# Weights prepared inside the attention block, three embedding slots and a later backward scan

## The edit

The block `prepare_weights` is gone. Its work stands in the attention block: the q, k, v and output weights in the first iteration (it = -3), the feed-forward weights in the next two (it = -2 and -1), with the float weights kept in the part of `resid` that late sequences fill. The two large loads are issued by ACT, the others by SP. The embedding has three slots of one tile each, in place of one of two tiles and one of one; `q1T` moves from slot 13 to 14, and ACT's centring of tokens is spread over steps 5, 6 and 7. The backward scan goes from step 1 to step 2 (the third). GpSimd adds the bias and multiplies the first tile of the norm ahead of adding the scans. Cut to its core:

```diff
     (8, "back2", OUTPUT),
-    (9, "tok01", EMBED),
+    (9, "tok0", EMBED),
     (10, "kT", PROJECT),
-    (11, "tok2", EMBED),
+    (11, "tok1", EMBED),
     (12, "q0T", PROJECT),
-    (13, "q1T", PROJECT),
+    (13, "tok2", EMBED),
+    (14, "q1T", PROJECT),
     (16, "shift0", MAXIMA),
...
+        rows = lambda t0, n: resid[:, t0:t0 + n, :].rearrange("p t e -> p (t e)")
+        down_b = rows(LATE + 32, 4).bitcast(BF16).rearrange("p (j e) -> p j e", j=NJ)
+        gu_b = rows(LATE + 24, 8).bitcast(BF16).rearrange("p (h n) -> p h n", h=HALVES)
+        down_f = rows(LATE + 16, 8).rearrange("p (j e) -> p j e", j=NJ)
+        gu_f = rows(LATE, 16).rearrange("p (h n) -> p h n", h=HALVES)
+        qkv_f = rows(LATE - 4, 4).rearrange("p (h n) -> p h n", h=HALVES)
+        wo_f = rows(LATE - 6, 2).rearrange("p (h n) -> p h n", h=HALVES)
+        ones = rows(LATE - 7, 1)[:, 0:128]
...
                     load_shift(0, m, 1 - parity)
-
+                if isinstance(it, int) and it == -EMBED:
+                    sp.dma_start(w.tokw[:, :], tokw_t).then_inc(vectors_loaded, 16)
+                    sp.dma_start(w.vec[:, :], vectors.broadcast_to((P, vectors.shape[1]))).then_inc(vectors_loaded, 16)
+                    sp.dma_start(w.qk_bias[:, :], qk_bias).then_inc(vectors_loaded, 16)
+
+            sp.dma_start(qkv_f, qkv_t.rearrange("(h p) n -> p h n", p=128)).then_inc(small_loaded, 16)
+            sp.dma_start(wo_f, wo_t.rearrange("(h p) n -> p h n", p=128)).then_inc(small_loaded, 16)
             run_iterations(sp, iteration)
 
...
-                if name in ("tok01", "tok2"):
-                    if name == "tok01":
+                if name.startswith("tok"):
+                    t = int(name[3])
+                    if t == 0:
                         pe.wait_ge(average_ready, b + 1)
-                    for i, t in enumerate((0, 1) if name == "tok01" else (2,)):
-                        last = nc.tensor.matmul(work_ps[0:P, E * i:E * (i + 1)], average[:, tile_cols(t)], w.tokw[:, :],
-                                                start=True, stop=True)
...
             def iteration(it, parity):
                 s, m = it + SCORES, it + MAXIMA
+                if isinstance(it, int) and it == -EMBED:
+                    pe.wait_ge(constants_set, CONSTANTS)
+                    pe.wait_ge(small_sums, 4)
+                    nc.tensor.matmul(maxima_ps[:, 0, 0:4], ones, sums[:, 0:4], start=True, stop=True).then_inc(small_total, 1)
+                    pe.wait_ge(vectors_loaded, 48)
+                if isinstance(it, int) and it == -PROJECT:
+                    pe.wait_ge(big_sums, 3)
+                    nc.tensor.matmul(maxima_ps[:, 1, 0:3], ones, sums[:, 4:7], start=True, stop=True).then_inc(big_total, 1)
+                    pe.wait_ge(small_set, 1)
+                if isinstance(it, int) and it == -MAXIMA:
+                    pe.wait_ge(big_scaled, 1)
                 for n in range(STEPS):
                     slot(2 * n, it)
...
-                (6, 0): [(centre_tokens, 0, EMBED)],
-                (6, 1): [(copy_heads, 1, SCORES)],
-                (7, 0): [(centre_tokens, 1, EMBED), (centre_tokens, 2, EMBED)],
+                (5, 1): [(centre_tokens, 0, EMBED)],
+                (6, 1): [(copy_heads, 1, SCORES), (centre_tokens, 1, EMBED)],
+                (7, 1): [(centre_tokens, 2, EMBED)],
...
+            def total_halves(i, load):
+                act.wait_ge(big_loaded[load], 16)
+                for h in range(2):
+                    n = source[i].shape[1] // 2
+                    at = 2 * (i - WU) + h
+                    nc.scalar.activation(ternary[i][:, h * n:(h + 1) * n, :], source[i][:, h * n:(h + 1) * n, :], ACT.Abs,
+                                         accum_out=half_sums[:, at:at + 1]).then_inc(big_halves, 1)
+
+            def make_ternary(i):
+                act.wait_ge(big_rounded, i - WG + 1)
+                nc.scalar.activation(ternary[i], source[i], ACT.Copy, bias=-MAGIC).then_inc(big_done, 1)
+
             def iteration(it, parity):
+                if isinstance(it, int) and it == -PROJECT:
+                    total_halves(WU, 0)
+                    total_halves(WD, 1)
+                    act.wait_ge(small_set, 1)
+                    act.wait_ge(vectors_loaded, 48)
+                if isinstance(it, int) and it == -MAXIMA:
+                    make_ternary(WG)
+                    make_ternary(WU)
+                    make_ternary(WD)
+                    act.wait_ge(big_done, 3)
+                    act.dma_start(gu_scratch, gu_b).then_inc(big_saved, 16)
+                    act.dma_start(down_scratch, down_b).then_inc(big_saved, 16)
                 for n in range(STEPS):
...
+            act.dma_start(gu_f, gu_t.rearrange("(h p) n -> p h n", p=128)).then_inc(big_loaded[0], 16)
+            act.dma_start(down_f, down_t.rearrange("(h p) n -> p h n", p=128)).then_inc(big_loaded[1], 16)
             run_iterations(act, iteration)
...
             def embed(name, d):
 
...
             def embed(name, d):
...
+                t = int(name[3])
+                if t == 0 and (not isinstance(d, int) or d > 0):
                     dve.wait_ge(h_centred_ready, d * TILES)
                 dve.wait_ge(filled[name], d + 1)
-                for i, t in enumerate((0, 1) if name == "tok01" else (2,)):
-                    last = nc.vector.scalar_tensor_tensor(
-                        out=resid_tile(d, t).rearrange("p a e -> p (a e)"), in0=work_ps[0:P, E * i:E * (i + 1)],
-                        scalar=ALPHA / 2, in1=vec("tok_b"), op0=ALU.mult, op1=ALU.add, accum_out=h_sum[:, t:t + 1])
-                last.then_inc(emptied[name], 1)
+                nc.vector.scalar_tensor_tensor(
+                    out=resid_tile(d, t).rearrange("p a e -> p (a e)"), in0=work_ps[0:P, 0:E],
+                    scalar=ALPHA / 2, in1=vec("tok_b"), op0=ALU.mult, op1=ALU.add, accum_out=h_sum[:, t:t + 1])\
+                    .then_inc(emptied[name], 1)
...
             extras = {
                 (0, 1): [(scan, 0, EMBED)],
-                (1, 3): [(scan, 1, EMBED)],
+                (2, 3): [(scan, 1, EMBED)],
...
+            def total_small():
+                dve.wait_ge(small_loaded, 32)
+                for i in SMALL:
+                    total_of(i, small_sums)
+
+            def scale_small():
+                dve.wait_ge(small_total, 1)
+                for i in SMALL:
...
+                                                   ALU.mult, ALU.max)
...
+                dve.wait_ge(small_step, 2)
+                for i in SMALL:
+                    last = nc.vector.tensor_scalar(source[i], source[i], inverse[:, i:i + 1], 1.0, ALU.mult, ALU.min)
+                last.then_inc(small_step, 1)
...
+                for i in SMALL:
+                    last = nc.vector.tensor_scalar(source[i], source[i], -1.0, MAGIC, ALU.max, ALU.add)
...
+                for i in SMALL:
+                    last = nc.vector.tensor_scalar(ternary[i], source[i], -MAGIC, None, ALU.add)
+                last.then_inc(small_set, 1)
+                dve.wait_ge(small_set, 1)
...
+            def total_big():
+                dve.wait_ge(big_loaded[0], 16)
+                total_of(WG, big_sums)
+                dve.wait_ge(big_halves, 4)
+                nc.vector.tensor_tensor(sums[:, WU:WD + 1], half_sums[:, 0:4:2], half_sums[:, 1:4:2], ALU.add)\
+                    .then_inc(big_sums, 2)
+
+            def round_big():
+                dve.wait_ge(big_total, 1)
+                for i in BIG:
...
+                last.then_inc(big_scaled, 1)
...
+                dve.wait_ge(big_scaled, 2)
+                for i in BIG:
+                    nc.vector.tensor_scalar(source[i], source[i], inverse[:, i:i + 1], 1.0, ALU.mult, ALU.min)\
+                        .then_inc(big_clipped, 1)
+                    dve.wait_ge(big_clipped, i - WG + 1)
+                    nc.vector.tensor_scalar(source[i], source[i], -1.0, MAGIC, ALU.max, ALU.add).then_inc(big_rounded, 1)
...
             def iteration(it, parity):
+                if isinstance(it, int) and it == -EMBED:
+                    dve.wait_ge(constants_set, CONSTANTS)
+                    total_small()
+                if isinstance(it, int) and it == -PROJECT:
+                    total_big()
+                    round_big()
+                if isinstance(it, int) and it == 0:
+                    dve.wait_ge(big_saved, 32)
                 for n in range(STEPS):
+                    if isinstance(it, int) and it == -EMBED and n == 2:
+                        scale_small()
+                        dve.wait_ge(vectors_loaded, 48)
...
@@ -981,17 +1001,22 @@
 
             def iteration(it, parity):
                 o, s, m, c, d = it + OUTPUT, it + SCORES, it + MAXIMA, it + PROJECT, it + EMBED
+                if isinstance(it, int) and it == -MAXIMA:
+                    wait_alone(pool, vectors_loaded, 48, passed)
+                    wait_alone(pool, small_set, 1, passed)
```

(134 more changed lines are left out.)

## The computation

```python
fwd, bwd = ewma_scan(x, 0.1), ewma_scan(x[::-1], 0.1)[::-1]     # along time
h = 0.5 * (fwd + bwd) @ W.T + b                                 # 128 -> 256
xn = rmsnorm(layernorm(h)); quantise each token of xn to 8 bits
q, k, v = xq @ ternary(wq, wk, wv).T + bias                     # 16 query heads, 8 key heads, d = 16
out = layernorm(softmax(q k' / 4) v) * g + b
h = h + quantise(rmsnorm(out)) @ ternary(wo).T + bo
z = layernorm(h)
h = h + quantise(silu(gate(z)) * up(z)) @ ternary(w_down).T     # inner size 1024
# ternary(w): s = mean |w|; clip(round(w / s), -1, 1) * s, one s for a whole matrix
```

## Baseline

| of before | value |
|---|---|
| median of the runs | 1854.07 us |
| the profiled execution's own time | 1854.88 us |
| its span in the trace | 1852.7 us, granted clock 0.979 |
| busy share of the span | PE 87%, DVE 83%, ACT 72%, POOL 53% |
| span 600 to 1000 us (ten iterations): busy | PE 372.9, DVE 351.1, ACT 318.8, POOL 247.2 us |
| there, PE's weight load L526 waits for DVE's maxima L717 | 103.1 us, 198 times |
| there, DVE's maxima L717 wait for PE | 24.5 us, 63 times |
| one maximum L717, one exponential L592 | 541 ns, 791 ns |
| one embedding readout L743 (DVE), one bias addition L979 (POOL) | 417 ns, 1815 ns |
| ACT's four sums of absolute values L209, at 12.16 us | 1.06, 1.04, 1.06, 1.04 us |
| ACT's three ternary copies L215, at 22.30 us | 1.91 us each |
| DVE's weight loops L248, L252, L256 | 27.09 to 30.9 us |
| first `PROJECT` of a sequence: PE transposes at 52.71, next embedding at 61.28 us | 8.57 us |

### One profiled run, no edit

The page is one execution under the profiler, slowest core; times in us unless marked ns, Lnnn a source line. Parts: engine busy times, 40 slices in busy tenths (PEclk is TensorE's granted clock), DMA queues, the critical chain, the costliest instruction groups (busy, mean ns, idle before and its releaser), DMA issues. The chain is left out here.

```text
span 1852.7 us, 38395 instructions
## 1 busy us (share of the span) xinstructions
PE 1607.2 (87%) x10466; PEld 936.1 (51%) x10466; DVE 1540.0 (83%) x3718; ACT 1342.0 (72%) x2701; POOL 982.8 (53%) x1678
## 2 busy tenths in 40 slices
PE   0489999999999999999999999999974888888887
PEld 0144455555455554445555445554432666666665
DVE  4378888888888888888888888888834999999997
ACT  2248877878777787787787787787674777767675
POOL 1335656666566656565656665665433444444443
PEclk9989999999999999999999999999996999999999
DMA  3223332333332333333333333233200010101011
GB/s 142 79 81 94 104 94 81 95 96 93 93 103 81 93 99 89 93 100 89 92 98 83 93 98 98 81 93 96 78 2 34 26 33 25 33 25 33 25 33 34
DMA packets 115014, 139.57 MB, mean 75 GB/s; under 512 B 8581, under 2 KB 101349, under 8 KB 114466
## 3 DMA queue, kind: packets, MB, share of 16 engines
q1 hardware_dynamic: 114978, 139.15, 26.9%
HBM read 68.81 MB, written 70.31 MB: 75 GB/s over the span
## 5 line engine op out<-in xcount | busy, mean ns | idle before, releaser
L717 DVE TENSOR_REDUCE maxima<-maxima_ps 125x1 f32<-125x375 f32 x1536 | 793.3, 541 | 111.4 <-PE maxima_ps L526 103.2
L592 ACT ACTIVATE probs<-scores_ps 125x750 f32<-125x750 f32 x768 | 589.8, 791 | 62.8 <-PE scores_ps L543 59.2
L526 PE MATMUL maxima_ps<-k_stack,q_stack 96*125 96x375 bf16 x1536 | 539.8, 357 | 80.4 <-DVE maxima L717 62.8
L526 PEld LDWEIGHTS maxima_ps<-k_stack,q_stack 96*125 96x125 bf16 x1536 | 207.8, 136 | 453.7 <-DVE maxima L717 342.2
L543 PE MATMUL scores_ps<-q_stack,k_stack 99*125 99x375 bf16 x1536 | 375.6, 326 | 2.0 <-ACT probs L592 1.7
L559 PE MATMUL heads_ps<-probs,values 125*32 125x375 f32 x3072 | 324.6, 495 | 0.0
L543 PEld LDWEIGHTS scores_ps<-q_stack,k_stack 99*125 99x125 bf16 x1536 | 209.4, 138 | 32.2 <-ACT probs L592 7.0
L1323 POOL TENSOR_SCALAR f_product_ints<-f_product,f_product_small 125x1024 f32<-125x1024 f32 x96 | 108.1, 1126 | 214.8 <-DVE f_product_small L1261 210.7
L1125 PE MATMUL gate_up_ps<-f_gu,f_x_ints_t 128*125 128x512 bf16 x768 | 183.6, 382 | 1.2 <-DVE f_product L1246 0.6
L1246 DVE SCALAR_TENSOR_TENSOR f_product<-gate_up_ps,f_gate_up_scale,f_silu 125x512 f32<-125x512 f32 x192 | 135.5, 745 | 18.8 <-ACT f_silu L1188 16.4
L1195 ACT ACTIVATE f_product_t<-turned_ps 128x1000 bf16<-128x1000 f32 x96 | 95.9, 999 | 54.6 <-PE turned_ps L1136 54.6
(11 more groups left out here) (131 smaller groups left out, 2645.9 us busy)
## 6 DMA issues: line engine op xcount, KB each, us to landing
q_stack<-q_scratch SPq DMA_DIRECT2D x64, 562.5 KB, 4.7
q_scratch<-parts SPq DMA_DIRECT2D x64, 281.2 KB, 3.2
k_stack<-k_scratch SPq DMA_DIRECT2D x64, 281.2 KB, 5.2
q_scratch<-parts SPq DMA_DIRECT2D x64, 187.5 KB, 3.8
out<-f_result SPq DMA_DIRECT2D x32, 375.0 KB
k_scratch<-parts SPq DMA_DIRECT2D x32, 281.2 KB, 3.1
x_sb<-x SPq DMA_DIRECT2D x32, 187.5 KB, 4.8
k_scratch<-parts SPq DMA_DIRECT2D x32, 187.5 KB, 3.8
```

What stands on the lines that cost most here:

```text
L526: nc.tensor.matmul(maxima_ps[0:P, u % 2, 0:T], q_stack[parity][0:ROWS, head, tile_cols(t)], k_stack[parity][0:ROWS, head // 2, :], start=T ...
L592: nc.scalar.activation(probs[:, n % TILES, 2 * k:2 * k + 2, :], scores_ps[0:P, k, :, 0:T], ACT.Exp, scale=float(D) ** -0.5).then_inc(probs ...
L717: nc.vector.tensor_reduce(maxima[:, t, head:head + 1], maxima_ps[0:P, u % 2, 0:T], axis=AX.X, op=ALU.max)\
```

## On the chip

The kernel now needs 0.52% more time.

After the change the kernel takes 1865.58 us (median of 4 runs, 1864.11 to 1867.0), beside 1854.88 us before (median of 4 runs, one more than in the table above). The ratio is 1.0052, with a 95% interval of 1.0035 to 1.007: slower by half a per cent. The profiled execution of after took 1864.11 us, with a span of 1862.2 us and a granted clock of 0.980.

What follows compares the result with a forecast made beforehand. The loop was taken as bound by the hand-over between PE and DVE's maxima, the start by attention waiting for the weights. Gains of 14.5 us at the start and 5 us in the loop gave 1834 us, 8 in 10 between 1819 and 1846.

Steps and rivals of the forecast that it cites:

- the sum: Start of the kernel: load of x 30 us earlier, less costs of 5, 5, 3.5 and 2 us, leaves 14.5 us.
- the small weights: Start, ahead of the first backward scan: their loops and scales stay there and take about 5 us.
- loads that compete: Start: the loads now compete with each other, costing about 2 us.
- ACT's four sums: Start: with their readouts they hold up the first transposes of tokens, costing 5 us.
- The last cost: Start: DVE's rounding of the large weights holds up the second sequence's scans; PROJECT covers most, about 3.5 us stay.
- The loop's gain from the scan's place: Loop: backward scan leaves a crowded step for maxima waiting 0.4 us; with sooner-freed bank, 0.15 us an iteration, 5 in all.
- One-tile slots free the bank sooner: Loop, embedding: one-tile slots free the bank sooner, part of the 0.15 us gained an iteration.
- GpSimd's order: Loop: GpSimd's sum of the scans comes about 3 us later, still some 1.5 us ahead of its matmul.
- The way to a slower kernel that the prediction named: Loop: scans' sum too late for its slot, about 1 us lost an iteration, about 1871 us; slower by over 0.2%: 0.06.

## Afterwards

### Why the prediction was wrong

It forecast 1834 us and a faster kernel: 14.5 us won at the start and 5 us in the loop. Measured were 1865.58 us, 0.52% slower. The main cause is the new place of the backward scan. With that scan alone put back into the second step the kernel took 1842.11 us, 0.9938 of before (0.9917 to 0.9958), where the change as it was stands at 1.0052. An iteration of the loop took 40.70 us with the change and 40.09 us with the scan put back, at the full clock in both.

- **The start: the sum near, two of its costs wrong.** The preparation no longer stands ahead of the attention, and the sum gave 14.5 us. With the weights alone moved, the first score matmul came 15.8 us earlier and the feed-forward block 13.4 us earlier; the medians differ by 10.5 us, so by the times the gain was smaller than forecast. In the trace after the change the first score matmul came 16.4 us earlier, but not by the terms of the sum. The load of x went out 30.5 us earlier, as forecast (30). From it to the first backward scan 7 us more were forecast, 5 for the small weights and 2 for loads that compete; it was 12 us more (18.1 against 6.1 us), as DVE waited for the small weights until 11.28 us. The load of the q, k and v weights took 7.9 us to land, 3.8 us before; the 2 us had no measurement behind them, and no run separates what the loads cost. Then 5 us were forecast for ACT's four sums in front of the first transposes of tokens; they held these up by 1.4 us at most, and from the scan to the transposes it was 14.2 us against 14.4 us before, nothing more. That the two errors nearly cancel is luck. The last cost was nearly right: DVE rounded the large weights from 34.76 to 42.2 us, mostly under the first projection, and from the transposes to the first score matmul it was 2.3 us more (3.5 were forecast).
- **The loop's gain from the scan's place: wrong, and this step decided it.** The prediction said that the scan (1.25 us) would leave a crowded step and stand before maxima that wait 0.4 us for PE, so that the loop would gain 0.15 us an iteration. The loop lost 0.96 us an iteration instead, 39.74 to 40.70 us. The scan grew to 1.52 us, because GpSimd's multiply of the norm's first tile now starts in the same moment; the prediction put the cost of meeting GpSimd at nothing. With that multiply moved behind the sum of the scans and nothing else, the scan took 0.99 us and an iteration 40.17 us: 0.53 of the 0.96 us. The late place without the meeting costs 0.08 us more (40.17 against 40.09 us with the scan put back). The remaining 0.35 us (40.09 against 39.74 us with the weights alone moved) are nearly all the slots.
- **What the scan's delay did further on.** Counted from the forward scan, the score matmuls of the next step began 0.5 us later (12.30 against 11.81 us). The half-size first embedding matmul won 0.4 us back on PE, but the norm's squares on ACT and its power on GpSimd stayed late, and DVE waited 0.81 us for them ahead of the norm's first scaling (0.20 us before), in the step just after that gain. That the wait is a result of the scan is read from the order of the trace, not isolated.
- **The slots: wrong sign in the loop.** "One-tile slots free the bank sooner" holds at the start, where they bring the fourth scan 5 to 6 us earlier, but in the loop three slots in place of two cost 0.3 us an iteration (40.05 against 39.74 us, weights moved and scan in its old place in both). Which part of the slots costs it, the third readout or the order around it, was not separated. The two cancel: 1842.77 us with three slots, 1844.12 us with two.
- **GpSimd's order: right that it is harmless by itself.** With the scan back in the second step and GpSimd's bias addition and first multiply still ahead of the sum of the scans, the kernel took 1842.11 us; with GpSimd's order put back too it took 1842.77 us. The way to a slower kernel that the prediction named, a sum of the scans too late for its slot, did not happen: in the trace after the change the sum ended at 643.62 us and its matmul began at 645.85 us.
- **What the sum left out: the clock.** An interval in which the granted clock falls to its lower level is about 1.6 us longer; the profiled runs have 3 of them after the change, 8 with the multiply moved. In these runs that hides half of what the shorter scan gives. With the multiply moved the kernel still took 1.0025 of before, while with the scan put back it took 0.9938. By the traces the 13.9 us between them are 2 us of the start, 0.08 us an iteration (2 us), 8 us of lowered clock and 1 us at the end. So, in time, the meeting with the multiply is only part of what the late place costs; with the scan late and short, the clock fell more often (8 intervals, and every second one with GpSimd's whole order put back). Why was not settled; no run separates it. The change as it was and the kernel with the scan put back have 3 such intervals each, and there the comparison is free of the clock: of 22.1 us between them where the feed-forward block begins, 17 are the length of the iteration.

The evidence was in the profile of before. The scan took 1.02 and 1.25 us in turn, and GpSimd's addition of the value bias took 1.63 us in the loop and 1.00 us at the start: both were signs that the two engines delay each other. The prediction read only DVE's own timeline around the new place, and not GpSimd's.

The Trainium skill, page "SBUF — State Buffer", section "SBUF: two separate sides", says that a DVE operation with two inputs in SBUF and a GpSimd operation that reads SBUF take one shared port pair as an exclusive lock, that whichever starts first keeps it, and that the other waits. The traces agree. The scan reads two operands in SBUF and takes 0.99 us alone. When it began with 0.73 us of the multiply still to run, it took 0.53 us more; with 0.46, 0.38 and 0.24 us of GpSimd's subtraction still to run, it took 0.26, 0.17 and 0.04 us more, and the operation of GpSimd kept its length each time. When the addition of the value bias began with 0.83 us of the scan still to run, the addition took 0.64 us more. So the second to start is the one that pays, by 0.2 us less than what the first had left.

### What to carry to other kernels

Before an operation of DVE is moved to another step, read GpSimd's timeline at the new place too: the same scan cost 0.99, 1.16 or 1.52 us by what GpSimd still had running when it began, and in each meeting the operation that began second paid. A meeting should fall on the engine that has time to spare. A gain at the start is paid once and a loss in a loop each time: here 17 us once against 0.96 us twenty-eight times. When one change bundles several edits, time each alone; here the one that moves a single line of a table decides the sign.

### What the runs showed of the hardware

- DVE's scan (two inputs in SBUF) and GpSimd's two-input operations delay each other, and the one that starts second pays. The scan takes 0.99 us alone, 1.52 us when it begins with a GpSimd multiply of 0.73 us, and 1.02 to 1.25 us when it begins with 0.23 to 0.46 us of a GpSimd subtraction left. A GpSimd addition of 125x384 takes 1.00 us alone and 1.63 us when it begins with 0.83 us of the scan left.
- PE's granted clock falls in the midst of a loop in which PE is over 90% busy: with the multiply moved it was 0.57 from 696 to 700 us, after a stretch in which PE was busy for 2.86 of 4 us and its longest wait was 1 us. An interval with such a fall is about 1.6 us longer (five of them 8.0 us before the change). The count differs between kernels with nearly the same instructions, from 2 to every second interval. Ten runs of the kernel with GpSimd's old order lie between 1854.62 and 1870.4 us; their mean granted clock was 0.981 in the fastest and 0.966 in the slowest.
